# LoRA values and x3 transposed on VectorE in 32x32 blocks instead of on TensorE

## The diff under test

The three transposes leave TensorE. VectorE does them instead, in blocks of 32x32: one operation each for the two sets of LoRA values, and 16 operations for x3, each of 32 partitions and 128 columns, whose four blocks go to four places. Their results lie in new SBUF tiles (`x3r`, `tr2`, `tdr`), which the high and low parts are made from. The mix of the next tile runs ahead of `down(t, p, 0)`, and ScalarE copies its result ahead of `a_high(t, 1)`. The high part of x3 now waits for the last chunk itself (`free`). Before the first tile, 24 filler matmuls stand where 4, the transposes and 10 stood.

```diff
-            def x3_high(t):
+            def x3_high(t, free=None):
                 act.wait_ge(s["x3t"], t + 1)
-                copy(x3s[0][:].rearrange("p k n -> p (k n)"), misc, ACT.Copy).then_inc(s["x3hi"], 1)
+                if free is not None:
+                    act.wait_ge(s["gu"], free)
+                copy(x3s[0][:].rearrange("p k n -> p (k n)"), x3r[:], ACT.Copy).then_inc(s["x3hi"], 1)
...
                 bd_high(t, first)
+                if not last:
+                    x3_copy(t + 1, 1 - p)
                 a_high(t, 1)
                 if not last:
-                    x3_copy(t + 1, 1 - p)
                     ad_high(t + 1, 1 - p, None if first else t)
                     b_high(t + 1, 1 - p, 0, t * 3 + 2)
-                    x3_high(t + 1)
+                    x3_high(t + 1, t * 3 + 3)
...
+            def x3_turn(t, p):
+                dve.wait_ge(s["x3n"], t + 1)
+                for i in range(GB):
+                    for j in range(GB):
+                        part = x3n[i * C:(i + 1) * C, p, :].rearrange("n (k f) -> n k f", f=P)[:, :, j * C:(j + 1) * C]
+                        turned = x3r[j * C:(j + 1) * C, :].rearrange("f (k n) -> f k n", n=P)[:, :, i * C:(i + 1) * C]
+                        last = V.transpose(turned, part)
+                last.then_inc(s["x3t"], 1)
...
+            def t_turn(t):
+                dve.wait_ge(s["tm"], t + 1)
+                V.transpose(tr2[:].rearrange("p u n -> p (u n)"), tm[:].rearrange("p u n -> p (u n)")
+                            ).then_inc(s["tmt"], 1)
+
+            def td_turn(t):
+                dve.wait_ge(s["tdm"], t + 1)
+                V.transpose(tdr[:], tdm[:]).then_inc(s["tdt"], 1)
...
                 act_mul(t, p, 1)
+                if not last:
+                    x3_turn(t + 1, 1 - p)
                 a_low(t, 1)
...
-            keep_warm(atp, 4)
-            x3_turn(0, 0)
-            keep_warm(atp, 10)
+            keep_warm(atp, 24)
...
                 chunk(p, 0, 1)
-                t_turn(t)
...
                 chunk(p, 1, 0)
-                if not first:
-                    td_turn(t - 1)
                 a_turn(t, 0)
...
                     pe.wait_ge(s["wlo"], 9)
+                if not last:
+                    mix(t + 1, 1 - p)
                 pe.wait_ge(s["adlo"], t + 1)
                 down(t, p, 0)
                 a_turn(t, 1)
-                if not last:
-                    mix(t + 1, 1 - p)
                 chunk(p, 2, 1)
                 lora_b(t, p, 2)
                 if not last:
-                    x3_turn(t + 1, 1 - p)
                     down(t, p, 1)
```

More of the change, by code:

```diff
@@ L169, in cond_resid_kernel @@
         x3s = [sb("x3_hi", [P, KT, TN], F32R), sb("x3_lo", [P, KT, TN], F32R)]
+        x3r = sb("x3r", [P, T])
         act_t = sb("act_t", [P, T])
@@ L173, in cond_resid_kernel @@
         ts2 = [sb("t_hi", [P, 2, P], F32R), sb("t_lo", [P, 2, P], F32R)]
+        tr2 = sb("tr2", [P, 2, P])
         tdm = sb("tdm", [P, P])
+        tdr = sb("tdr", [P, P])
         tds = [sb("td_hi", [P, P], F32R), sb("td_lo", [P, P], F32R)]
@@ L586, in t_high @@
                 act.wait_ge(s["tmt"], t + 1)
-                copy(ts2[0][:].rearrange("p u n -> p (u n)"), misc[:, 0:2 * P], ACT.Copy).then_inc(s["thi2"], 1)
+                copy(ts2[0][:], tr2[:], ACT.Copy).then_inc(s["thi2"], 1)
             def td_high(t):
                 act.wait_ge(s["tdt"], t + 1)
-                copy(tds[0][:], misc[:, 0:P], ACT.Copy).then_inc(s["tdhi"], 1)
+                copy(tds[0][:], tdr[:], ACT.Copy).then_inc(s["tdhi"], 1)
             ag_high(0, True)
@@ L798, in x3_low @@
                 dve.wait_ge(s["x3hi"], t + 1)
-                tt(x3s[1][:].rearrange("p k n -> p (k n)"), misc, x3s[0][:].rearrange("p k n -> p (k n)").bitcast(F32),
+                tt(x3s[1][:].rearrange("p k n -> p (k n)"), x3r[:], x3s[0][:].rearrange("p k n -> p (k n)").bitcast(F32),
                    ALU.subtract).then_inc(s["x3lo"], 1)
+            def x3_turn(t, p):
[6 more added lines that the diff above has]
+                last.then_inc(s["x3t"], 1)
             def t_mask(t, p):
@@ L807, in t_mask @@
                    mask[:].unsqueeze(1).unsqueeze(3).to_broadcast([P] + dup), ALU.mult).then_inc(s["tm"], 1)
+            def t_turn(t):
[5 more added lines that the diff above has]
+                V.transpose(tdr[:], tdm[:]).then_inc(s["tdt"], 1)
             def t_low(t):
                 dve.wait_ge(s["thi2"], t + 1)
-                tt(ts2[1][:].rearrange("p u n -> p (u n)"), misc[:, 0:2 * P],
-                   ts2[0][:].rearrange("p u n -> p (u n)").bitcast(F32), ALU.subtract).then_inc(s["tlo2"], 1)
+                tt(ts2[1][:], tr2[:], ts2[0][:].bitcast(F32), ALU.subtract).then_inc(s["tlo2"], 1)
             def act_mul(t, p, q):
@@ L834, in td_low @@
                 dve.wait_ge(s["tdhi"], t + 1)
-                tt(tds[1][:], misc[:, 0:P], tds[0][:].bitcast(F32), ALU.subtract).then_inc(s["tdlo"], 1)
+                tt(tds[1][:], tdr[:], tds[0][:].bitcast(F32), ALU.subtract).then_inc(s["tdlo"], 1)
             def out_sum(t, p, stored=None):
@@ L850, in _ @@
             tt(x1_lo[:], xa[:], x1_hi[:].bitcast(F32), ALU.subtract).then_inc(s["x1lo"], 1)
+            x3_turn(0, 0)
             x3_low(0)
@@ L856, in tile_dve @@
                 t_mask(t, p)
+                t_turn(t)
                 if not first:
@@ L861, in tile_dve @@
                     td_mask(t - 1, 1 - p)
+                    td_turn(t - 1)
                 act_mul(t, p, 0)
@@ L882, in _ @@
             td_mask(NT - 1, 1)
+            td_turn(NT - 1)
             td_low(NT - 1)
@@ L944, in mix @@
                 mm(misc, wbd[:, p, 0, :], x1_lo[:], start=False, stop=True).then_inc(s["x3mm"], 1)
[L946 to L950, removed]
             def chunk(p, q, u):
@@ L972, in lora_b @@
                 last.then_inc(s["gu"], 1)
[L974 to L982, removed]
             def a_turn(t, q):
@@ L1086, in _ @@
             down_half(0, range(j0, j0 + 2))
-            td_turn(NT - 1)
             down_half(0, range(j0 + 2, j1))
```

## What the kernel has to compute

```python
x = x + conv(x)                               # L0
x = x + einsum('bct,bcd->bdt', x, W1[cond])   # L1
x = x + einsum('bct,bcd->bdt', x, W2[cond])   # L2; the sum is "x3" below
def lora_add(base, inp, A, B):                # 16 ranks, A and B chosen per batch element
    t = einsum('bri,bni->bnr', A[idx], inp)
    return base + einsum('bor,bnr->bno', B[idx], t) * 0.5
gate = lora_add(x @ W_gate.T, x, A_gate, B_gate)      # 512 -> 1376
up   = lora_add(x @ W_up.T, x, A_up, B_up)
act  = silu(gate) * up
x = x + lora_add(act @ W_down.T, act, A_down, B_down) # 1376 -> 512
```

## Where the time went without the edit

| what | value |
|---|---|
| time, median of 3 (lowest to highest) | 1084.07 us (1083.23 to 1085.55) |
| the profiled execution: time, span | 1087.87 us, 1086.1 us |
| busy: PE, DVE, ACT, POOL | 97%, 24%, 37%, 45% of the span |
| chain that ended last, by engine | PE 93%, DMA 3%, DVE 2% |
| granted clock of TensorE, mean | 0.997 of full |
| PE transposes: L949 (x3), L977 (gate, up), L982 (down) | x128, x64, x32; 0.27 us each from start to end |
| one mix, first start to last end | 0.85 us |
| the copy of x3 by ScalarE (L542) | 0.60 us |
| first tile: mix ends, copy ends, first chunk starts | 116.5, 117.2, 119.6 us |
| VectorE before L823 (at_lo), idle in one tile | 4.85 us, until ScalarE's at_hi |

### Profiler output for the unedited kernel

One profiled execution on the slowest core, in us unless ns is written; L12 is line 12 of the kernel. 1 busy time (PEld: TensorE's weight loads), 2 busy tenths in 40 slices (PEclk: granted clock), 3 DMA queues, 4 the chain that ended last, 5 costly groups with the idle time before them and its releaser, 6 DMA issues.

```text
span 1086.1 us, 18858 instructions
## 1 busy us (share of the span) xinstructions
PE 1054.7 (97%) x6136; PEld 928.8 (86%) x6136; DVE 264.7 (24%) x519; ACT 405.2 (37%) x627; POOL 484.8 (45%) x301
## 2 busy tenths in 40 slices
PE   3899899999999999999999999999999999999998
PEld 3665699888889899998898998999888889989997
DVE  8333112222222222222221222122222212221222
ACT  7002234434433443343344334333434433343341
POOL 0604355445445444545454454445454544544441
PEclk9999999999999999999999999999999999999999
DMA  9699442424333333424243333434242433334320
GB/s 342 220 397 333 127 115 92 133 59 140 92 111 101 104 108 101 120 85 133 64 135 97 108 99 99 119 100 117 83 133 69 135 94 105 100 99 123 102 74 20
DMA packets 100979, 135.49 MB, mean 125 GB/s; under 512 B 26395, under 2 KB 59420, under 8 KB 100956
## 3 DMA queue, kind: packets, MB, share of 16 engines
q1 hardware_dynamic: 100380, 135.12, 40.3%
q10 hardware_dynamic: 576, 0.08, 0.1%
HBM read 118.11 MB, written 16.99 MB: 124 GB/s over the span
## 4 chain that ended last, share of the span: by engine, by line
PE 93%; DMA 3%; DVE 2%; SPq 1%; issue 0%; ACT 0%; DVEq 0%
PE ps L959 45%; PE ps L1001 26%; PE ps L969 7%; PE ps L931 5%; PE ps L990 4%; DMA tr<-kpad 1%; PE ps L949 1%; DMA x1p<-yo 1%; PE ps L1024 1%; PE ps L1023 1%; PE ps L941 1%; PE ps L942 1%; PE ps L944 1%; PE ps L977 1%; SPq L208 0%
## 5 line engine op out<-in xcount | busy, mean ns | idle before, releaser
L959 PE MATMUL ps<-wg_hi,x_hi 128*128 128x512 f32 (+2 forms) x768 | 296.3, 386 | 0.4 <-DVE x_lo L799 0.4
L959 PE MATMUL ps<-wg_lo,x_hi 128*128 128x512 f32 (+2 forms) x768 | 290.7, 378 | 0.0
L959 PE MATMUL ps<-wg_hi,x_lo 128*128 128x512 f32 (+2 forms) x768 | 290.6, 378 | 0.0
L468 POOL TENSOR_TENSOR bst<-braw,bst 128x1024 fp32r<-128x1024 f32 (+1 forms) x96 | 213.0, 2219 | 112.7 <-ACT bst L567 112.7
L959 PEld LDWEIGHTS ps<-wg_hi,x_lo 128*128 128x128 f32 x768 | 144.5, 188 | 25.5
L583 ACT ACTIVATE at_hi<-ps 128x512 fp32r<-128x512 f32 (+1 forms) x95 | 53.4, 562 | 300.1 <-PE ps L990 298.6
L959 PEld LDWEIGHTS ps<-wg_hi,x_hi 128*128 128x128 f32 x768 | 144.9, 189 | 22.5 <-issue 0.6
L959 PEld LDWEIGHTS ps<-wg_lo,x_hi 128*128 128x128 f32 x768 | 144.8, 189 | 21.6
L1001 PE MATMUL ps<-wd_hi,at_hi 128*128 128x288 f32 x696 | 153.5, 302 | 0.0
L1001 PE MATMUL ps<-wd_hi,at_lo 128*128 128x288 f32 x696 | 149.1, 296 | 0.0
L1001 PE MATMUL ps<-wd_lo,at_hi 128*128 128x288 f32 x696 | 148.6, 295 | 0.0
(11 more groups left out here) (150 smaller groups left out, 1104.9 us busy)
## 6 DMA issues: line engine op xcount, KB each, us to landing
braw<-in_tb SPq DMA_DIRECT2D x256, 128.0 KB, 2.7
braw<-in_tb SPq DMA_DIRECT2D x128, 96.0 KB, 2.4
adraw<-in_tad SPq DMA_DIRECT2D x128, 88.0 KB, 2.0
tr<-kpad SPq DMA_DIRECT2D x16, 512.0 KB, 6.7
x1p<-yo SPq DMA_DIRECT2D x16, 512.0 KB, 5.6
xb<-in_x SPq DMA_DIRECT2D x32, 256.0 KB, 2.9
agraw<-in_ta SPq DMA_DIRECT2D x128, 64.0 KB, 2.0
bdraw<-in_tbd SPq DMA_DIRECT2D x128, 64.0 KB, 2.2
```

The costliest lines, as they stand in the source:

```text
L468: sub(v, b_from(p, q), v.bitcast(F32), ALU.subtract).then_inc(s["blo"], 1)
L959: last = mm(bank[:, 0:n], x3s[a][:, k, :], wgs[b][:, k, o:o + n], start=(k == 0 and a + b == 0), stop=False, skip_group_check=True)
```

## Expected

The prediction took TensorE, busy for 97% of the span, to bound the kernel. From 1084 us it took off 25.5 for the transposes and added 2.5 at the start: 1061 us, range 1056 to 1069.

## Timing with the edit

New time over old: 0.9864, so faster.

The kernel after takes 1070.37 us in the median of 4 runs (1069.72 to 1071.57), the kernel before 1084.81 us (median of 4): ratio 0.9864, 95% interval 0.9844 to 0.9884. That is 14.4 us less. The forecast was 1061 us, 1056 to 1069: the direction held, the size did not, and the time lies outside the range.

What follows compares the result with a forecast made beforehand.

Steps and rivals of the forecast that it cites:

- TensorE bounds the kernel, and seven transposes leave its queue: TensorE, steady tiles: seven transposes fewer and two slow re-entries save 0.8 us a tile, 25.5 us over 32 tiles.
- the slow pair behind the transposes: TensorE: the first pair of products behind x3's transposes takes 0.35 us instead of 0.26; two such re-entries cost 0.18 us.
- What 16 operations on x3 cost VectorE: VectorE, on the path to the second down products: about 0.21 us per 128-column operation, 3.4 us for 16.
- The slope of the forecast: VectorE: 1 ns a column, used to go from 0.31 us at 224 columns to about 0.21 us at 128.
- The deadline: VectorE: the activations' low part must start by 535.65 for products at 536.4; holds up to 0.31 us an operation.
- a block row of 0.4 us: Strongest way to end slower: at 0.4 us or more on VectorE, low part 1.45 us late in 31 tiles, near 1108.
- Only at the start is the turn exposed, 2.5 us back: First tile: VectorE's turn of x3 takes 3.4 us instead of about 0.7, so 2.5 us of the gain is lost.

## Review

### Why the direction was right and the size wrong

The kernel became 14.4 us faster because seven transposes a tile left TensorE's queue, which is worth 0.78 us a tile. It missed the forecast of 23 us mainly because VectorE's 16 operations on x3 took 5.05 us instead of 3.4: the low part of the activations, which stands behind them, came late, and TensorE lost 0.22 us in each of 31 tiles, 6.8 us in all.

**TensorE bounds the kernel, and seven transposes leave its queue: right.** The forecast put them at 0.8 us a tile, from the distances between the starts of neighbouring matmuls and the slow pair behind the transposes (its terms add up to 0.81, which over 32 tiles is 25.9 us; it wrote 25.5). Where VectorE's 16 operations on x3 are split so that nothing waits for them, the tile is 29.18 instead of 29.96 us: 0.78 us.

**What 16 operations on x3 cost VectorE: the step that failed.** The forecast said about 0.21 us for one of 128 columns and 3.4 us for 16, from two neighbours that add PSUM and SBUF data and start 0.31 us apart at 224 columns. One operation takes 303 ns in the trace (298 to 308 in all 512), and the next starts only when it is done: 16 take 5.05 us. The row of these operations in the trace after, and from one tile the transposes of the LoRA values of gate and up (256 columns) and of down (128):

```profile
L815 DVE STREAM_TRANSPOSE x3r<-x3n x512: 298/303/308, 114.5 to 1027.3; 32x128 f32<-32x128 f32 x171
...
505.47 0.45 DVE L828 STREAM_TRANSPOSE tr<-tm 128x256 f32<-128x256 f32 x1
...
510.88 0.31 DVE L833 STREAM_TRANSPOSE tdr<-tdm 128x128 f32<-128x128 f32 x1
```

The term was read from the distance between the starts of two neighbours that overlap: they are 0.39 us long and start 0.31 us apart. The operations on x3 don't overlap, so each costs its whole duration. The slope of the forecast, 1 ns a column, was right: the transposes of 128 and 256 columns take 312 and 445 ns in the median, 1.04 ns a column, with about 0.18 us on top that doesn't depend on the columns. In the kernel before, VectorE's operation on 128 columns of PSUM (`tdm`) took 0.29 us from start to end; 16 of that length, one behind the other, are 4.6 us.

Why the operations on x3 don't overlap stays open. That they read SBUF is not enough: the low part of x3 has both its inputs in SBUF and ends at 531.18, and the next operation starts at 531.11. Each operation on x3 also writes to other partitions than the one before it, and no run separates that from the transposing itself.

The Trainium skill, "VectorE: DVE Perf Modes", section "The TRN2 errata — SBUF-src ops pay a fixed extra latency per instruction", says that operations of VectorE that read SBUF pay a fixed latency each, so that many small ones pay it many times, and it gives a measured fixed term of about 150 cycles at 0.96 GHz. With 128 columns that would be about 290 ns, an estimate by that page; the trace has 303. Here it agrees, though no run tried a source in PSUM for these operations.

**The deadline was right, and it was just missed.** The forecast worked out that the low part of the activations arrives in time as long as one operation takes no more than 0.31 us, and it named a block row of 0.4 us as the way to lose, at 1.45 us a tile. The true distance between starts is about 0.315 us, just over the limit: the low part came late enough to delay the second down products by 0.22 us in each of 31 tiles (0.12 of waiting and 0.10 of a slow first pair), 6.8 us in all. This wait is the main cause of the missing gain. With 12 operations ahead of the low part and 4 behind it, the wait was gone, the tile fell from 29.40 to 29.18 us and the time to 1064.7 us, inside the forecast's range.

**"Only at the start is the turn exposed, 2.5 us back": about right in sum, by luck, and not in its parts.** The turn, VectorE's operations on x3 for the first tile, took 5.04 us there, TensorE paused 4.57 us ahead of its first chunk, and that chunk started 8.7 us behind the first mix instead of 4.3. In the pause the granted clock fell to 0.50, and the first two chunks took 7.2 us; with 36 more filler matmuls ahead of them, and with the operations on x3 split, the pause was 0.29 us and they took 4.7. Against this, a wait of 2.3 us for the first activations and one of 0.9 us for the LoRA values disappeared, since those were ready by the time TensorE came. In the kernel before, the granted clock had fallen too, behind that wait of 2.3 us (0.50 from 132 to 134 us; in the kernel after it is 1.00 from 130 to 136 us), and the chunk there took 4.1 us where 2.9 are usual. So about 6.8 us were added and 4.4 taken off, 2.4 in sum, and the forecast had neither the clock nor the waits that disappeared. From the first mix to the first activation transposes of the fourteenth tile the trace is 5.4 us shorter (406.65 to 401.26), where 13 tiles of 0.56 us would give 7.3: by this reading the start lost 1.9 us.

**The sum.** The forecast was 25.5 - 2.5 = 23 us. The trace from the first mix on gained 15.4: about 31 x 0.78 = 24.2 from the transposes, less 6.8 from the late low part, less 1.9 at the start, make 15.5. The measured difference of medians, 14.4, lies 1 us from it; the stage ahead, which isn't touched, differed by 2.8 us between the two profiled executions.

**What each part was worth.** With only the LoRA values moved, the tile was 29.64 us: three transposes fewer on TensorE, for two short operations on VectorE with slack, gave 0.32 us a tile. Moving x3 gave 0.24 us more with all 16 operations ahead of the low part of the activations, and 0.46 us with 12 ahead of it and 4 behind.

### What to carry to other kernels

Work that moves from the bounding engine to an idle one is gained only as far as the in-order queue of the idle engine lets its other deliveries through: look for what stands behind the moved block, and put the delivery with the nearer deadline inside or ahead of it. When a deadline leaves little room, price many small operations by their full duration, and take distances between starts only from rows of the same operation on the same kind of block. A longer first delivery can cost a bounding engine its clock as well as the pause, but whether that counts is seen only at the next wait behind it.

### What the runs showed of the hardware that was not expected

The low part of x3 took 0.69 us in the kernel before, where it read one operand from PSUM, and 2.13 us in the median after, where both operands lie in SBUF. The operation and its size are the same. In the kernel after GpSimd ran at that time:

```profile
526.75 2.09 POOL L466 TENSOR_TENSOR wd_lo<-adraw,wd_hi 128x704 fp32r<-128x704 f32 x1 [4.02 <-ACT wd_hi L565]
528.79 1.84 POOL L471 TENSOR_TENSOR bst<-braw,bst 128x768 fp32r<-128x768 f32 x1
```

GpSimd's operation began at 528.79, VectorE's at 529.05; VectorE's ended 0.55 us after GpSimd's, at 531.18. In the first tile, where GpSimd stood idle, the same operation took 0.69 us, the least of the row:

```profile
L805 DVE TENSOR_TENSOR x_lo<-x3r,x_hi x32: 691/2131/2143, 120.2 to 1029.2; 128x512 fp32r<-128x512 f32 x32
```

In the kernel before it took 0.69 us in every tile, with GpSimd busy beside it (in one tile GpSimd ran from 536.97 to 538.83, VectorE from 537.67). The Trainium skill, "SBUF — State Buffer", section "SBUF: two separate sides", says that an operation of VectorE with two SBUF inputs and one of GpSimd that reads SBUF exclude each other for their whole length; the trace agrees, with 0.69 and 2.13 us. It cost nothing in this kernel, as x_lo still ended 0.43 us ahead of the next tile's first chunk. The operations on x3, with one SBUF input, didn't change with GpSimd busy or idle (298 to 308 ns).
